# Depthwise 3x3 taps of q and k: three per row as ScalarE products added by DMA, in a ring of three buffers, and row 0 without products

**Profile.** How to read it: one execution, slowest core, us unless ns; L and a number is a source line. 1 busy time by engine, 2 the same in 40 slices (tenths; PEclk the granted TensorE clock), 3 DMA queues, 4 the chain that set the end, 5 groups by cost and what they waited for, 6 DMA issues and landing times.

```text
span 1791.5 us, 25211 instructions; the slowest of 8 cores (1770.3 to 1791.5 us)
## 1 busy us (share of the span) xinstructions
PE 1404.0 (78%) x10058; PEld 773.4 (43%) x10058; DVE 1572.0 (88%) x1143; ACT 1064.6 (59%) x2329; POOL 126.6 (7%) x150
## 2 busy tenths in 40 slices
PE   0002687988988988888978988978978599999986
PEld 0001123454454444444445445434424366565664
DVE  5876486999989999999999999998985999999891
ACT  0000546777766877877877787767675455555431
POOL 0000000000000000000000000000000011111000
PEclk9999899999989999999999999989998899999997
DMA  9996553453543644643633634633455387777662
GB/s 311 344 345 215 129 146 93 114 150 91 124 113 87 164 106 97 162 104 90 171 86 96 173 92 106 177 82 100 136 169 118 85 193 179 180 181 171 151 124 45
DMA packets 40164, 259.78 MB, mean 145 GB/s; under 512 B 7184, under 2 KB 7568, under 8 KB 24176
## 3 DMA queue, kind: packets, MB, share of 16 engines
q0 software_dynamic: 20736, 104.87, 30.4%
q1 hardware_dynamic: 19312, 153.31, 25.0%
HBM read 147.00 MB, written 25.18 MB: 96 GB/s over the span
## 4 chain that ended last, share of the span: by engine, by line
PE 43%; ACT 26%; DMA 14%; DVE 8%; issue 8%; POOLq 0%; POOL 0%; ACTq 0%; SPq 0%; DVEq 0%
PE psum L465 13%; PE psum L488 10%; ACT junk L723 8%; DMA result<-second_mem 8%; PE psum L470 7%; DMA u_mem<-x_img 7%; ACT u_mem L679 6%; ACT second_mem L754 5%; DVE conv_mem L995 5%; PE psum L518 5%; ACT qk_mem L702 3%; ACT result L736 2%; PE psum L600 2%; PE psum L617 2%; PE psum L585 2%
## 5 line engine op out<-in xcount | busy, mean ns | idle before, releaser
L995 DVE SCALAR_TENSOR_TENSOR conv_mem<-u_mem,taps,conv_mem 128x2048 f32<-128x2048 f32 (+1 forms) x747 | 1208.6, 1690 | 5.6 <-ACT u_mem L679 4.7
L465 PE MATMUL psum<-x_ring,w_main 128*128 128x512 f32 (+1 forms) x1104 | 430.9, 634 | 122.0 <-ACT u_mem L679 104.3
L679 ACT ACTIVATE u_mem<-psum,u_bias 128x512 f32<-128x512 f32 x382 | 241.9, 688 | 227.2 <-PE psum L470 227.2
L465 PEld LDWEIGHTS psum<-x_ring,w_main 128*128 128x128 f32 (+1 forms) x1104 | 134.8, 169 | 298.9 <-ACT u_mem L679 178.3
L470 PE MATMUL psum<-x_ring,w_rest 64*128 64x512 f32 (+1 forms) x1104 | 242.0, 649 | 0.0
L723 ACT ACTIVATE junk<-conv_mem 128x256 f32<-128x256 f32 x576 | 232.2, 425 | 0.2
L488 PE MATMUL psum<-u_mem,pair_diag 128*128 128x512 f32 x384 | 189.7, 648 | 35.3 <-ACT qk_mem L702 35.3
L518 PE MATMUL psum<-qk_mem 128*96 128x192 f32 x1024 | 191.8, 350 | 23.4 <-ACT qk_mem L702 23.4
L518 PEld LDWEIGHTS psum<-qk_mem 128*96 128x96 f32 x1024 | 177.5, 176 | 44.2 <-ACT qk_mem L702 27.2
L754 ACT ACTIVATE second_mem<-u_mem,taps 128x1024 f32<-128x1024 f32 (+1 forms) x114 | 168.7, 1510 | 40.8 <-DMA result<-second_mem 40.8
L510 PEld LDWEIGHTS psum<-ident,conv_mem 128*128 128x128 f32 x1152 | 123.8, 141 | 127.0 <-issue 99.2
(11 more groups left out here) (88 smaller groups left out, 977.7 us busy)
## 6 DMA issues: line engine op xcount, KB each, us to landing
x_ring<-x_k SPq DMA_DIRECT2D x34, 1536.0 KB, 7.6
u_mem<-x_img SPq DMA_DIRECT2D x23, 2048.0 KB, 19.5
result<-second_mem POOLq DMA_DIRECT2D x34, 1024.0 KB, 7.5
x_ring<-x_v SPq DMA_DIRECT2D x18, 1536.0 KB, 7.8
result<-second_mem POOLq DMA_DIRECT2D x34, 512.0 KB, 4.7
logits_mem<-second_mem POOLq DMA_DIRECT2D x32, 512.0 KB, 6.4
qk_mem<-second_mem POOLq DMA_DIRECT2D x14, 1024.0 KB, 11.4
out_dram<-x_own SPq DMA_DIRECT2D x16, 768.0 KB, 7.9
```

Source lines behind the costliest of these rows:

```text
L465: pe.matmul(to, w_main[:, col:col + width], x_ring[:, x_set % 2, s:s + 3:2, :], start=True, stop=False)
L679: ins = act.activation(rows, bank, ACT.Identity, bias=u_bias[:, i:i + 1])
L995: dve.scalar_tensor_tensor(acc, u[m][:, (g + dy) % 4, :, dx:dx + W], taps[:, i, k:k + 1], before, ALU.mult, ALU.add).then_inc(taps_done[m], 1)
```

**Timings so far.**

| Measured | Before |
|---|---|
| Device time, two runs | 1,796.66 and 1,855.82 us |
| Profiled execution: its own time, its span | 1,793.29 us, 1,791.5 us |
| Span of the eight cores | 1,770.3 to 1,791.5 us |
| Busy: PE, DVE, ACT | 1,404.0 us (78%), 1,572.0 us (88%), 1,064.6 us (59%) |
| DMA queue of GpSimd (`software_dynamic`) | 104.87 MB, 30.4% of 16 engines |
| Other dynamic DMA queue | 153.31 MB, 25.0% |
| Landing of one add: k0, q0, k_rest (median) | 7.5, 4.7, 6.4 us |

**Computes.**

```python
def conv_attention(x, qkv_w, dw_w, proj_w, temperature):       # x: (2, 192, 256, 256), f32
    qkv = einsum('oc,bchw->bohw', qkv_w, x)                     # 1x1 convolution to 576 channels
    qkv = conv_general_dilated(qkv, dw_w, (1, 1), 'SAME', feature_group_count=576)   # 3x3, each channel alone
    q, k, v = split(qkv, 3, axis=1)
    q, k, v = (t.reshape(b, 8, 192, -1) for t in (q, k, v))     # 8 heads
    q, k = l2norm(q), l2norm(k)
    attn = softmax(einsum('bhcn,bhdn->bhcd', q, k) * temperature, axis=-1)
    out = einsum('bhcd,bhdn->bhcn', attn, v).reshape(b, 192, 256, 256)
    return einsum('oc,bchw->bohw', proj_w, out)

x = x + conv_attention(group_norm(x, groups=32), ...)
```

**Patch.** For q and k (k0, q0, k_rest) ScalarE now makes three products (taps 0, 1 and 2) for each row from row 1 on, and VectorE six taps. The first product goes straight into the row's buffer in a ring of three (`conv_of`); the other two go one after the other through a product buffer of the tile's own (`product_mem`), and an accumulating DMA adds each in place. VectorE adds its taps in place. Row 0 has no products: VectorE does all nine taps, the first as a plain product. v keeps two products a row, in place too, in a ring of four. The wait for a free row buffer moves from VectorE to ScalarE (`free_conv`). ScalarE makes the third product of k0 before, and those of q0 and k_rest after, `groups[1]` of the row's fills. The biases of k0 are made ahead of those of the other tiles at the start. The squares write into one scratch buffer instead of two.

```diff
-FIRST_ON_DVE = 2
-ON_DVE = len(TAPS) - FIRST_ON_DVE
-
-
-def tap_count(r, k):
-
-    return ON_DVE * r + k - FIRST_ON_DVE + 1
-
-
 DVE_TILES = ["k0", "q0", "k_rest"]
+PRODUCTS = {m: 3 if m in DVE_TILES else 2 for m in DVE_TILES + STAGE2}
+
+
+def products(m, r):
+
+    return 0 if m in DVE_TILES and r == 0 else PRODUCTS[m]
+
+
+def tap_count(m, r, k):
+
+    return sum(len(TAPS) - products(m, n) for n in range(r)) + k - products(m, r) + 1
+
+
+def made(m, r, n):
+
+    return sum(products(m, i) for i in range(r)) + n + 1
+
+
+def added(m, r, n):
+
+    return sum(products(m, i) - 1 for i in range(r) if products(m, i)) + n
...
+        product_mem = sb("product_mem", [P, 16, W])
...
-        conv = {"k0": two(0, 8), "q0": two(16, 4), "k_rest": two(24, 4), "q_rest": [conv_mem[:, 32:36]] * 2,
-                "v0": two(0, 8) + [conv_mem[:, 24:32]], "v_rest": two(16, 4) + [junk[0][:, :, :]]}
+        conv = {"k0": two(0, 8) + [result_slots[:, 0:8]], "q0": two(16, 4) + [result_slots[:, 8:12]],
+                "k_rest": two(24, 4) + [logits_mem[:, 0:4 * W].rearrange("p (s w) -> p s w", w=W)],
+                "q_rest": [conv_mem[:, 32:36]] * 3,
+                "v0": two(0, 8) + [conv_mem[:, 24:32], qk_mem[:, 2 * HEADS * W:].rearrange("p (s w) -> p s w", s=8)],
+                "v_rest": two(16, 4) + [conv_mem[:, 32:36], junk[:, :, :]]}
+        product_of = {"k0": product_mem[:, 0:8], "q0": product_mem[:, 8:12], "k_rest": product_mem[:, 12:16],
+                      "v0": product_mem[:, 0:8], "v_rest": product_mem[:, 8:12]}
+
+        def conv_of(m, r):
+            if m in STAGE1:
+                return conv[m][r % 3]
+            return conv[m][(r - 1) % 4] if r else conv[RING_OF[m]][(ROWS1 + r) % 3]
...
-            def add_second(m, r):
-
-                pool.wait_ge(first_made[m], r + 1)
-                pool.wait_ge(second_made[m], r + 1)
-                pool.dma_start(first(m, r), second(m, r), accum_op=ALU.add).then_inc(second_added[m], DMA)
+            def add_product(m, r, n):
+
+                pool.wait_ge(product_made[m], made(m, r, n))
+                pool.dma_start(conv_of(m, r), product_of[m], accum_op=ALU.add).then_inc(product_added[m], DMA)
+
+            def add_products(tiles, r):
+                for n in range(1, max(PRODUCTS[m] for m in tiles)):
+                    for m in tiles:
+                        if n < PRODUCTS[m]:
+                            add_product(m, r, n)
...
-            for r in range(ROWS1):
-                for m in DVE_TILES:
-                    add_second(m, r)
+            for r in range(1, ROWS1):
+                add_products(DVE_TILES, r)
...
-                            tile, step, k = (RING_OF[m], before, 2) if before < SETS1 else (m, before - SETS1, 2)
-                            if before < SETS1 and before >= ROWS1:
-                                step, k = ROWS1 - 1, 5 if before == ROWS1 else LAST
-                            act.wait_ge(taps_done[tile], tap_count(step, k))
+                            tile, row, rows = (RING_OF[m], before, ROWS1) if before < SETS1 else (m, before - SETS1, ROWS2)
+                            if row >= rows:
+                                act.wait_ge(taps_done[tile], tap_count(tile, rows - 1, 5 if row == rows else LAST))
+                            else:
+                                if products(tile, row):
+                                    act.wait_ge(product_made[tile], made(tile, row, products(tile, row) - 1))
+                                row, k = (row - 1, 5) if products(tile, row) == 3 else (row, 2)
+                                act.wait_ge(taps_done[tile], tap_count(tile, row, k))
...
+            def free_conv(m, r):
+
+                if m in STAGE1:
+                    if r >= 3:
+                        used(act, m, r - 3)
+                elif r < 3:
+                    used(act, RING_OF[m], ROWS1 - 3 + r)
+                elif r == 3:
+                    used(act, *(("k_rest", ROWS1 - 1) if m == "v0" else ("q_rest", ROWS1 - 2)))
+                elif r == 4:
+                    act.wait_ge(scores_done, ROWS1)
+                    act.wait_ge(squared, len(squares))
+                else:
+                    act.wait_ge(attended_made, 4 * (r - 3))
+
+            def product(m, r, n):
                 g, i = first_set(m) + r, NAMES.index(m)
                 act.wait_ge(u_evac, u_count(g, m))
-                if m in STAGE2 and r == 2:
-                    act.wait_ge(scores_done, ROWS1)
-                    used(act, "q_rest", ROWS1 - 2)
-                elif r or m in STAGE2:
-                    tile, step = (m, r - 1) if r else (RING_OF[m], ROWS1 - 1)
-                    act.wait_ge(taps_done[tile], tap_count(step, FIRST_ON_DVE))
-                act.activation(first(m, r), u[m][:, g % 4, :, 0:W], ACT.Identity, scale=taps[:, i, 0:1]).then_inc(first_made[m], 1)
-
-            def second_tap(m, r):
-                g, i = first_set(m) + r, NAMES.index(m)
-
-                if m == "k0":
-                    before = [("q0", r), ("k_rest", r)]
-                elif m in ("q0", "k_rest"):
-                    before = [("k0", r + 1)]
-                elif m == "v0":
-                    before = [("v_rest" if r <= 2 else "v0", r)] if r else [("q0", ROWS1), ("k_rest", ROWS1)]
+                if n == 0:
+                    free_conv(m, r)
+                    to = conv_of(m, r)
                 else:
-                    before = [("v0", r + 1)] if r < 2 else [("v_rest", r)]
-                    if r == 2:
-                        act.wait_ge(squared, len(squares))
-                for tile, steps in before:
-                    if steps:
-                        act.wait_ge(second_added[tile], DMA * steps)
-                act.activation(second(m, r), u[m][:, g % 4, :, 1:1 + W], ACT.Identity, scale=taps[:, i, 1:2]).then_inc(second_made[m], 1)
+                    tile, row, last = (m, r, n) if m in STAGE1 or added(m, r, n) > 1 else (RING_OF[m], ROWS1 - 1, PRODUCTS[RING_OF[m]])
+                    if added(tile, row, last) > 1:
+                        act.wait_ge(product_added[tile], DMA * (added(tile, row, last) - 1))
+                    to = product_of[m]
+                act.activation(to, u[m][:, g % 4, :, n:n + W], ACT.Identity, scale=taps[:, i, n:n + 1]).then_inc(product_made[m], 1)
 
             def begin_products(tiles, r):
-
                 for m in tiles:
-                    first_tap(m, r)
-                    if m == tiles[0]:
-                        second_tap(m, r)
+                    product(m, r, 0)
+                    product(m, r, 1)
 
             def end_products(tiles, r):
-                for m in tiles[1:]:
-                    second_tap(m, r)
+                for m in tiles:
+                    for n in range(2, PRODUCTS[m]):
+                        product(m, r, n)
...
-            taken = 0
-            for m in DVE_TILES:
-                n = u_count(0, m)
-                take_u(first_fills1[taken:n])
-                first_tap(m, 0)
-                taken = n
-                if m == "k0":
-                    second_tap(m, 0)
-            for m in DVE_TILES[1:]:
-                second_tap(m, 0)
             n = u_count(1, DVE_TILES[-1])
-            take_u(first_fills1[taken:n])
+            take_u(first_fills1[:n])
             begin_products(DVE_TILES, 1)
...
                 take_u(groups[0])
                 take_pixels("k0", r, (0, 1))
                 if r + 2 < ROWS1:
-                    end_products(DVE_TILES, r + 2)
+                    end_products(DVE_TILES[:1], r + 2)
                 take_u(groups[1])
                 take_pixels("k0", r, (2, 3))
                 if r + 2 == ROWS1:
-                    first_tap("v0", 0)
-                elif r + 1 == ROWS1:
-                    end_products(STAGE2, 1)
+                    product("v0", 0, 0)
+                elif r + 2 < ROWS1:
+                    end_products(DVE_TILES[1:], r + 2)
                 take_u(groups[2])
...
-                acc = before = conv[m][r % len(conv[m])]
-                if k == FIRST_ON_DVE:
-                    before = first(m, r)
-                    dve.wait_ge(second_added[m], DMA * (r + 1))
-
-                    if m in STAGE2 and r >= 3:
-                        dve.wait_ge(attended_made, 4 * (r - 2))
-                    elif m in STAGE2 and r == 2:
-                        used(dve, "k_rest", ROWS1 - 1)
-                        dve.wait_ge(squared, len(squares))
-                    elif m in STAGE2:
-                        used(dve, RING_OF[m], ROWS1 - 2 + r)
-                    elif r >= 2:
-                        used(dve, m, r - 2)
+                acc = conv_of(m, r)
+                if k == products(m, r):
+                    if k:
+                        dve.wait_ge(product_added[m], DMA * added(m, r, k - 1))
                 else:
-                    dve.wait_ge(taps_done[m], tap_count(r, k - 1))
```

(95 more changed lines are left out.)

44 lines of the change are left out of this document (16 added, 28 removed).

**Predicted.** VectorE bounds the q and k stage; after the change three engines stand within half a microsecond. At 32.2 us a row, 56 us saved less at most 3 us for row 0 takes 1,793 to about 1,740 us; predicted 1,742, range 1,700 to 1,800.

**Outcome.** Slower: a run takes 4.2% more time than it did.

| | Before | After |
|---|---|---|
| Median device time | 1,796.47 us (10 runs) | 1,870.57 us (11 runs) |
| Ratio to before | 1 | 1.042, 95% interval 1.038 to 1.046 |
| Profiled execution: its own time, its span | 1,793.29 us, 1,791.5 us | 1,863.89 us, 1,862.1 us |
| Busy: PE, DVE, ACT | 1,404.0, 1,572.0, 1,064.6 us | 1,425.8, 1,440.6, 1,181.7 us |
| DMA queue of GpSimd | 104.87 MB, 30.4% | 167.79 MB, 46.7% |

What follows compares the result with a forecast made beforehand.

Steps and rivals of the forecast that it cites:

- VectorE bounds stage 1: In the stage making q and k rows, VectorE is the bound: seven taps of 4.90 us, 34.3 us a row.
- ScalarE's work rises by 4.3 us to 29.7 us a row: In the q and k stage, one product of 1,995 ns and two of 1,141 ns join 25.4 us a row.
- The wait of 28.1 us for the added buffer goes too, as the ring has buffers of its own: ScalarE's 28.1 us of waiting for the added buffer, in the stretch 400 to 1,200 us, would disappear.
- 32.2 us a row: Estimated row time of the q and k stage after the change: 1.8 us off each of 31 rows, 56 us.
- Doubled DMA traffic is close to mattering but not the bound: DMA traffic for adding doubles; the engines' busy share of the stretch goes from 0.47 to about 0.8.
- Row 0 on VectorE costs 3 us at most: Row 0 gets two more VectorE taps, 9.8 us, but skips start waits for products and DMAs; 3 us lost at most.
- The rival, ScalarE's waits for TensorE persisting in full: ScalarE in q and k rows: 29.7 + 7.4 = 37.1 us, ending about 1,890 us; slower by over 2% had chance 0.15.
- slack: Part of ScalarE's 7.4 us a row of waits for input products and row-pair convolution, squeezed out by a shorter period.

**Why the prediction was wrong.**

The main cause of the measured outcome: each q or k tile has a single product buffer, and ScalarE, working in program order, cannot write the third product before the DMA add of the second has landed, 7.6 to 12.6 us after its issue. ScalarE stands 3.0 us a row for that, on top of 29.6 us of work, and TensorE starves behind it. With only the add of the second product cut to one slot of 256 columns (the rest of it is never added) the kernel took 0.9705 of the time before; with only the add of the third cut, at the same number of bytes to add, it took 1.040, like the full change at 1.042.

Point by point:

- **VectorE bounds stage 1: right before the change, mis-sized.** The prediction added up durations, 4.90 us for one tap of all three tiles, 34.3 us a row, more than the 34.0 us that a row took. The durations of neighbouring instructions overlap. In the kernel before, six taps of all three tiles, 18 instructions, fill the 27.93 us between the two starts below, 4.65 us a tap, so seven are 32.6 us. With the third product left out and the rest of the change kept, VectorE was busy for 799.75 of 800 us at 32.5 us a row. The kernel before had 33.9 us, and 31.2 of its 31.4 idle us of 800 ended with ScalarE's squares of an older row in one of the two buffers. The prediction read 768.6 of 800 as full and did not count that wait, which is gone with three buffers. With two products a row the rest of the change gained 3%.

```profile
1251.53 28.01 DVE L995 SCALAR_TENSOR_TENSOR conv_mem<-u_mem,taps,conv_mem 128x2048 f32<-128x2048 f32 x18
1279.46 2.35 DVE L995 SCALAR_TENSOR_TENSOR conv_mem<-u_mem,taps,result 128x2048 f32<-128x2048 f32 x1
```

- **ScalarE's work rises by 4.3 us to 29.7 us a row: right.** It rose from 25.3 to 29.6.
- **"The wait of 28.1 us for the added buffer goes too, as the ring has buffers of its own": this step failed.** The ring holds the sums, but the products still pass through one buffer for each tile, twice a row. The wait was put at nothing and grew from 1.2 to 3.0 us a row. Before, the three tiles shared one product buffer of eight slots, so that one was written twice a row as well, but only the second products of q0 and k_rest came soon after an add that they had to wait for, that of k0; that made 12 waits in 23.6 rows. Now all three tiles write again soon after, which made 33 waits in 22 rows, three in every second row. The diff showed it: `product` waits on `product_added` before every product but the first, and the third products stood only a few moves behind the second ones, against a landing time that the profile gave as 4.7 to 7.5 us with half the adds.
- **32.2 us a row: wrong, mostly by that wait.** Measured 36.4. On 29.7 us of work it left 2.5 us for all of ScalarE's waits; they came to 6.7, of which 3.0 for adds and 3.7 for TensorE. With the first adds cut to a slot the row took 800/24.4 = 32.8 us: 715.46/24.4 = 29.3 us of ScalarE's work, 0.1 us for adds and 3.3 us for TensorE. So the work was right, the hand-over was put 0.8 us too low, and the missing term was the add. The stall costs a little more than itself: the full change against that run has 2.9 us more of waiting for adds a row, but takes 3.6 us more.
- **Doubled DMA traffic is close to mattering but not the bound: right.** The DMA share came to 0.74 of the stretch, for about 0.8 expected. With one whole add for each tile and row, 138 GB/s went with the fast kernel and 123 GB/s with the slow one.
- **Row 0 on VectorE costs 3 us at most: right.** The first scores started at 294.2 us against 294.4.
- **The rival, ScalarE's waits for TensorE persisting in full (37.1 us a row, 1,890 us): near in its time by luck, wrong in its reason.** Those waits fell from 7.4 to 3.7 us a row, as the prediction said that slack would; the waits for adds took their place.

What the added ScalarE work does without the waits is also measured: with both adds cut to one slot the ratio is 0.981, with only the first cut 0.9705, with two products and whole adds 0.970. Taking the tap off VectorE brought nothing even then: ScalarE's work and its waits for TensorE come to 32.8 to 33.2 us a row, and VectorE with seven taps needed 32.5. A version with whole adds and two product buffers for a tile was not tried, so that such buffers would remove the loss is argued and not shown.

**What to carry to other kernels.**

Before moving work to an engine that runs in program order, list for each new instruction the buffer it writes and what frees it; if that is a DMA, its issue-to-landing time must fit between the two writes in that engine's own order, or there must be a second buffer. Sum a bound from start-to-start times, not from durations, and if the engine that should be full shows a few per cent of idle time, look at its releaser first: here the change without the moved tap gained 3%, most of it probably by the third row buffer, and the tap moved beside it cost 7%. Look at landing times row by row, not at their median: here they fitted in one row and were too long in the next. Moving a waiting instruction later helps only if its buffer is not needed sooner by the next one, and if the engine fed by this one has enough ahead.

**What the runs showed of the hardware.**

**TensorE ran at half clock after a stall.** In the full change TensorE waited 4.18 us for ScalarE, ending at 755.41 us, soon after waits of 0.77 and 1.78 us. The windows around it (us, TensorE's busy time, granted clock, DMA share, GB/s):

```profile
742.00:753.00 11.00, 7.44 (x32) 1.00 1.05 266
753.00:757.00 4.00, 1.59 (x2) 0.71 1.06 219
757.00:761.00 4.00, 4.00 (x7) 0.50 1.01 201
761.00:765.00 4.00, 4.00 (x26) 0.93 0.50 98
765.00:780.00 15.00, 15.00 (x66) 1.00 0.87 245
```

The granted clock was 0.50 from 757 to 761 us, 1.2 of 2.4 GHz, and 1.00 again from 765 us. The four matmuls behind the wait took 3.78 us, those at 747.16 us had taken 1.98 us. The Trainium skill, in "TensorE: Matmul & The Clock Gate", Part 1, calls the throttled state the default one, which activity releases; the trace agrees, with 0.50 after the idle stretch and 1.00 again once TensorE was at work. Over 400 to 1,200 us TensorE's busy time was 670.95/22 = 30.5 us a row with the full change and 716.23/24.4 = 29.4 us with the first adds cut, for the same matmuls.

**An add of half a megabyte can take as long as one of a whole.** With the full change the adds of 512 KB into `conv_mem` landed in 8.5 us (median), those of 1,024 KB in 7.7 us, and those of 128 KB, with both adds cut, in 2.7 us. The same windows show the DMA engines full (share 1.05 and 1.06) from 742 to 757 us, as the adds of three tiles and a load of x, issued at 739.60 us, fell together. It is not the bytes a second of the whole stretch: with the add of the third product cut to one slot the DMA share was 0.52 instead of 0.74, and the adds of 512 KB into `conv_mem` still took 10.1 us. The Trainium skill, in "DMA: Bandwidth & Descriptors", section "Anatomy of one DMA — SWDGE (gpsimd) path", gives a fit of 2.0 us plus the bytes over 436 KB a microsecond. By it, as an estimate, 128 KB takes 2.3 us and 1,024 KB 4.4 us. The small adds agree roughly with the 2.7 us measured; the whole ones took 7.7 us, so for adds within SBUF under this load the measurement decides.
